# The last norm and rotation: the rotation table built by rank on 32 partitions and spread by on-chip transfers

**Profiler page.** One profiled execution on the slowest core, in us unless ns is written; L12 is line 12 of the kernel. 1 busy time (PEld: TensorE's weight loads), 2 busy tenths in 40 slices (PEclk: granted clock), 3 DMA queues, 4 the chain that ended last, 5 costly groups with the idle time before them and its releaser, 6 DMA issues.

```text
span 75.1 us, 2081 instructions
## 1 busy us (share of the span) xinstructions
PE 66.6 (89%) x476; PEld 57.5 (77%) x476; DVE 49.0 (65%) x177; ACT 46.1 (61%) x153; POOL 45.3 (60%) x146
## 2 busy tenths in 40 slices
PE   4999999999899999999999999999999999992000
PEld 4975578769599999999999999975446999991000
DVE  4998867854651274778777777766753096988920
ACT  0251669939699655677677665633738498697400
POOL 5991487456146277678888695442490075779870
PEclk9999999999999999999999999999999999999965
DMA  0591499854871538365343560000000000011132
GB/s 1 168 195 18 92 353 366 309 145 146 235 223 16 161 126 228 127 151 168 105 128 140 140 153 4 4 0 0 0 0 0 9 0 0 9 42 46 35 79 70
DMA packets 7923, 7.86 MB, mean 105 GB/s; under 512 B 1990, under 2 KB 5032, under 8 KB 7912
## 3 DMA queue, kind: packets, MB, share of 16 engines
q1 hardware_dynamic: 7156, 7.38, 33.5%
q10 hardware_dynamic: 660, 0.16, 1.1%
q0 software_dynamic: 96, 0.20, 0.9%
HBM read 7.21 MB, written 0.52 MB: 103 GB/s over the span
## 4 chain that ended last, share of the span: by engine, by line
PE 77%; DVE 5%; POOL 5%; ACT 4%; issue 3%; DVEq 2%
PE bank L576 17%; PE bank L591 17%; PE bank L620 8%; PE bank L457 6%; PE bank L470 3%; PE bank L501 3%; POOL out_x L1255 3%; PE bank L506 2%; PE bank L588 2%; PE bank L599 2%; PE bank L625 2%; PE bank L626 2%; PE bank L464 1%; ACT y_a L793 1%; PE bank L538 1%
## 5 line engine op out<-in xcount | busy, mean ns | idle before, releaser
L745 ACT ACTIVATE hT<-bank,vecT 128x128 f32<-128x128 f32 x56 | 16.2, 368 | 8.0 <-PE bank L576 8.0
L591 PE MATMUL bank<-wo,hT 128*128 x112 | 14.8, 275 | 0.0
L576 PE MATMUL bank<-xs,wi_st 128*128 128x128 f32 x112 | 14.7, 276 | 0.0
L591 PEld LDWEIGHTS bank<-wo,hT 128*128 128x128 f32 x112 | 13.7, 192 | 0.0
L576 PEld LDWEIGHTS bank<-xs,wi_st 128*128 128x128 f32 x112 | 13.5, 192 | 0.0
L1206 POOL COPY xs<-x1T 128x32 f32 x54 | 8.9, 209 | 3.4 <-ACT x1T L735 2.4
L779 ACT ACTIVATE h<-bank,vecT 128x512 f32<-128x512 f32 (+1 forms) x13 | 7.5, 589 | 4.5 <-PE bank L620 3.2
L1217 POOL TENSOR_TENSOR rstd<-vpe,mhalf 128x1 f32<-128x1 f32 x14 | 8.1, 575 | 1.2
L982 DVE TENSOR_SCALAR z<-bank,mv,rstd 128x128 f32<-128x128 f32 x14 | 5.7, 410 | 4.1 <-POOL rstd L1217 1.9
L1216 POOL TENSOR_SCALAR vpe<-mv 128x1 f32<-128x1 f32 x14 | 3.2, 226 | 8.4 <-DVE mv L975 8.4
L457 PE MATMUL bank<-busy 128*128 128x128 f32 x38 | 7.1, 346 | 1.1 <-DVE busy L838 1.1
(11 more groups left out here) (191 smaller groups left out, 139.8 us busy)
## 6 DMA issues: line engine op xcount, KB each, us to landing
wi_st<-in_L_cond_Wi SPq DMA_DIRECT2D x14, 256.0 KB, 2.9
x_tok<-in_x SPq DMA_DIRECT2D x2, 256.0 KB, 4.0
out_x<-y SPq DMA_DIRECT2D x15, 16.0 KB
w<-in_L_cond_w_sr SPq DMA_DIRECT2D x1, 128.0 KB, 3.5
w2s<-in_L_cond_w_sr SPq DMA_DIRECT2D x1, 128.0 KB, 3.1
out_x<-y ACTq DMA_DIRECT2D x5, 16.0 KB
ew<-in_L_cond_expert_W ACTq DMA_DIRECT2D x1, 64.0 KB, 3.3
up_rows<-in_L_cond_up_W SPq DMA_DIRECT2D x1, 64.0 KB, 3.8
```

The costliest lines, as they stand in the source:

```text
L576: last = T.matmul(up_chunk(w, c), wi_st[:, w % 3, c * P:(c + 1) * P], xs[:, w % NXS, :], start=True, stop=True)
L591: last = T.matmul(o, hT[:, w % 2, c * P:(c + 1) * P], wo[:, bass.ds(e, 1), c, :], start=False, stop=(c == NC1 - 1))
L745: last = V.activation(hT[:, w % 2, c * P:(c + 1) * P], up_chunk(w, c), ACT.Gelu, bias=vecT[:, bass.ds(e * NC1 + (R_BI + c), 1)])
```

**Starting point.**

- time, median of 3: 76.46 us (75.76 to 76.84)
- profiled execution: 76.83 us, its span 75.1 us
- TensorE: busy 66.6 us, 89% of the span
- VectorE: 49.0 us, 65%
- ScalarE: 46.1 us, 61%
- GpSimd: 45.3 us, 60%
- chain that ended last: PE 77%, DVE 5%, POOL 5%, ACT 4%, issue 3%

**Reference program.**

```python
x = L0(x, id0)   # adapter, one of 16 experts, LayerNorm
x = L1(x, id1)   # gelu MLP 128->512->128, one of 8 experts, LayerNorm
y = x + branch(x, id2)        # L2: one of three small MLPs
z = (y - mean(y)) * rsqrt(var(y) + 1e-5) * gamma + beta
# L3, theta and phi of the sequence; z in fours
out = [z0*ct + z1*st, -z0*st + z1*ct, z2*cp + z3*sp, -z2*sp + z3*cp]
```

**Change tried.** Gamma, beta and the signed sines and cosines are multiplied together once, on 32 partitions (one for each rank), into `turn_r` of three rows of 128: gamma times cosines, gamma times sines, and the rotated beta. VectorE does this in passes 3, 4 and 5 of the L1 loop. Then SyncE copies each rank's 1.5 KB row to the 32 partitions of its sequence with one transfer, 32 transfers in all, four behind each Wi load from window 6 on. At the end VectorE multiplies a tile by both tables in one instruction of 256 columns, adds the halves with neighbours swapped, and scales by the root and adds the beta in a third; ScalarE has no part in the rotation any more. Tile 4 and tile 5 become groups of their own in separate banks, GpSimd adds tile 5, and tile 7 is stored two and two sequences by SyncE and ScalarE instead of three and one. Earlier in the kernel VectorE computes `spread_o` ahead of the L0 statistics, and reads its first block numbers after the L0 affine step and not before it.

```diff
-GROUPS_2 = ((0, 1), (2, 3), (4, 5), (6,), (7,))
+GROUPS_2 = ((0, 1), (2, 3), (4,), (5,), (6,), (7,))
-LAST_BANK = (7, 0, 6, 2, 3)
+LAST_BANK = (7, 0, 6, 1, 2, 3)
+POOL_SUMS = (5,)
-SP_ROWS = {0: range(BT), 2: range(BT), 3: range(BT), 7: range(BT - 1)}
-ACT_ROWS = {4: range(BT), 7: range(BT - 1, BT)}
+SP_ROWS = {0: range(BT), 2: range(BT), 3: range(BT), 7: range(BT // 2)}
+ACT_ROWS = {4: range(BT), 7: range(BT // 2, BT)}
...
@@ SyncE
-            with sp.Fori(0, (NW - 5) // 3) as i:
-                for k in range(3):
-                    e = window_expert(ENG.SP, i * 3 + (5 + k))
-                    sp.wait_ge(up_done, i * 6 + 2 * (3 + k))
-                    load_wi(e, (5 + k) % 3)
+            for w in range(5, NW):
+                e = window_expert(ENG.SP, w)
+                sp.wait_ge(up_done, 2 * (w - 2))
+                load_wi(e, w % 3)
+                if w >= NW - NT:
+                    if w == NW - NT:
+                        sp.wait_ge(turn_r_ready, 1)
+                    t = w - (NW - NT)
+                    for r in range(BT):
+                        b = BT * t + r
+                        sp.dma_start(turn[r * S:(r + 1) * S, t, :, :], turn_r[b:b + 1, None, :, :].to_broadcast([1, S, 3, D])
+                                     ).then_inc(turn_ready, 16)
...
@@ VectorE, ahead of and in the L1 loop
-            blocks = window_blocks(ENG.DVE, 0)
-            dve.wait_ge(tile_consts, 1)
-            dve.wait_ge(order_c_ready, 1)
-            V.scalar_tensor_tensor(spread_o[:, :], tile_less_rank[:, :], order_c[:, 0:1], of_tile[:, :], ALU.add, ALU.mult
-                                   ).then_inc(spread_o_ready, 1)
...
+            blocks = window_blocks(ENG.DVE, 0)
...
+            def table_steps(n):
+
+                if n == 0:
+                    dve.wait_ge(ld_rows, 32)
+                    dve.wait_ge(sines_r_ready, 1)
+                    for k in range(2):
+                        V.tensor_tensor(fours(turn_r[:, k, :]), fours(g2r), angles(4 * k), ALU.mult)
+                elif n == 1:
+                    for k, dst in enumerate((turn_r[:, 2, :], be_sin)):
+                        last = V.tensor_tensor(fours(dst), fours(be2r), angles(4 * k), ALU.mult)
+                    made.append(step(last))
+                else:
+                    after(made[0])
+                    V.tensor_tensor(turn_r[:, 2, :].rearrange("b (m f) -> b m f", f=2),
+                                    turn_r[:, 2, :].rearrange("b (m f) -> b m f", f=2),
+                                    swapped(be_sin), ALU.add).then_inc(turn_r_ready, 1)
...
                 if w + 1 < NW:
                     residual(w + 1, blocks[w + 1][0])
+                if 3 <= w < 6:
+                    table_steps(w - 3)
                 if w >= 1:
                     normalize(w - 1)
...
@@ VectorE, the end
+            def l2_turn(g):
...
+                    last = V.tensor_tensor(parts[:, t, :, :], tile2(t)[:, None, :].to_broadcast([P, 2, D]),
+                                           turn[:, t, 0:2, :], ALU.mult)
...
+            def l2_norm(g):
...
+                    V.scalar_tensor_tensor(y[:, t, :], total[:, t, :], rstd[:, t:t + 1], turn[:, t, 2, :],
+                                           ALU.mult, ALU.add).then_inc(y_ready, 1)
...
@@ GpSimd, the end
             scatter_tile(1)
-            for g in (2, 3, 4):
+            rstd_of(L0_SUMS + 2, GROUPS_2[2])
+            rstd_of(L0_SUMS + 3, GROUPS_2[3])
+            sum_tile(5)
+            for g in (4, 5):
                 rstd_of(L0_SUMS + g, GROUPS_2[g])
```

More of the change, by code:

```diff
@@ L71 @@
 GROUPS_0 = ((0, 2, 4, 6), (5, 7), (1, 3))
-GROUPS_2 = ((0, 1), (2, 3), (4, 5), (6,), (7,))
-LAST_BANK = (7, 0, 6, 2, 3)
-POOL_SINES = 0
-POOL_SUM = 2
+GROUPS_2 = ((0, 1), (2, 3), (4,), (5,), (6,), (7,))
+LAST_BANK = (7, 0, 6, 1, 2, 3)
+POOL_SUMS = (5,)
 L0_BANK = (4, 3, 5)
@@ L82 @@
             (1, 4, QUARTERS[1]), (1, 0, QUARTERS[1]), (1, 1, QUARTERS[1])]
-QUARTER_OF = (0, 0, 1, 2, 2)
-SP_ROWS = {0: range(BT), 2: range(BT), 3: range(BT), 7: range(BT - 1)}
-ACT_ROWS = {4: range(BT), 7: range(BT - 1, BT)}
-Y_COUNT = {0: 1, 1: 2, 2: 3, 3: 4, 6: 5, 7: 6}
+QUARTER_OF = (0, 0, 1, 1, 2, 2)
+SP_ROWS = {0: range(BT), 2: range(BT), 3: range(BT), 7: range(BT // 2)}
+ACT_ROWS = {4: range(BT), 7: range(BT // 2, BT)}
 def conditional_layers(nc, x, idx_domain, idx_expert, idx_cond, theta, phi,
@@ L216, in conditional_layers @@
         h3 = sb("h3", [P, 2, HC])
[L217 to L222, removed]
+        g2r = sb("g2r", [B, D])
+        be2r = sb("be2r", [B, D])
+        turn_r = sb("turn_r", [B, 3, D])
+        turn = sb("turn", [P, NT, 3, D])
+        be_sin = sb("be_sin", [B, D])
+        parts = sb("parts", [P, NT, 2, D])
+        total = sb("total", [P, NT, D])
         y = sb("y", [P, NT, D])
@@ L275, in conditional_layers @@
         scattered, order_c_ready = sem("scattered"), sem("order_c_ready")
-        z2_ready, yb_ready, yb_dve_ready, y_ready, y_pool_ready = (
-            sem("z2_ready"), sem("yb_ready"), sem("yb_dve_ready"), sem("y_ready"), sem("y_pool_ready"))
-        ya_ready = sem("ya_ready")
+        turn_r_ready, turn_ready = sem("turn_r_ready"), sem("turn_ready")
+        y_ready = sem("y_ready")
+        parts_ready, total_ready = sem("parts_ready"), sem("total_ready")
         w_sum_ready, w_mean_ready = sem("w_sum_ready"), sem("w_mean_ready")
@@ L361, in store_tile, with fours, angles, swapped @@
                 queue.dma_start(out_rows[bass.ds(c, S), :], y[r * S:(r + 1) * S, t, :]).then_inc(stored, 16)
[L363 to L377, removed]
+        def fours(v):
+            return v.rearrange("b (q f) -> b q f", f=4)
+        def angles(k):
+            return sines_r[:, None, k:k + 4].to_broadcast([B, D // 4, 4])
+        def swapped(v):
+            return v.rearrange("p (m f) -> p m f", f=2)[:, :, ::-1]
         x_view = x.rearrange("(t r) s d -> (r s) t d", r=BT)
@@ L430, in _ @@
             for dst, v in ((g2r, g2), (be2r, be2)):
-                sp.dma_start(dst[:, :], everywhere(v, P)).then_inc(ld_rows, 16)
+                sp.dma_start(dst[:, :], everywhere(v, B)).then_inc(ld_rows, 16)
             e = window_expert(ENG.SP, 4)
@@ L434, in _ @@
             load_wi(e, 1)
-            with sp.Fori(0, (NW - 5) // 3) as i:
-                for k in range(3):
-                    e = window_expert(ENG.SP, i * 3 + (5 + k))
-                    sp.wait_ge(up_done, i * 6 + 2 * (3 + k))
-                    load_wi(e, (5 + k) % 3)
+            for w in range(5, NW):
[10 more added lines that the diff above has]
+                                     ).then_inc(turn_ready, 16)
             order = {t: tile_rows(ENG.SP, t, rows) for t, rows in SP_ROWS.items()}
             for t, rows in SP_ROWS.items():
-                sp.wait_ge(y_ready, Y_COUNT[t])
+                sp.wait_ge(y_ready, t + 1)
                 store_tile(sp, t, rows, order[t])
@@ L632, in last_layer @@
                 pe.wait_ge(w_last_ready, 1)
+                if LAST_BANK[g] == L2_BANK[1, 4]:
+                    pe.wait_ge(l2_gelu, L2_ORDER.index((1, 4, QUARTERS[1])) + 1)
                 for t in GROUPS_2[g]:
@@ L708, in _ @@
                          ang[:, 0:2, None].to_broadcast([B, 2, 2]), ACT.Sin)
-            V.activation(sines[:, 4:8:2], ang[:, 2:4], ACT.Sin)
-            V.activation(sines[:, 5:8:2], ang[:, 2:4], ACT.Sin, scale=-1.0).then_inc(sines_ready, 1)
+            V.activation(sines[:, 5:8:2], ang[:, 2:4], ACT.Sin)
+            V.activation(sines[:, 4:8:2], ang[:, 2:4], ACT.Sin, scale=-1.0).then_inc(sines_ready, 1)
             def squares_0(g):
@@ L786, in l2_squares @@
                 last.then_inc(sumsq_ready, 1)
[L788 to L795, removed]
             for n in range(7):
@@ L801, in _ @@
                 l2_gelu_of(n)
-            l2_cosines(0)
             l2_squares(1)
@@ L805, in _ @@
                 l2_gelu_of(n)
-            l2_cosines(1)
-            for g in (2, 3, 4):
+            order = {t: tile_rows(ENG.Activation, t, rows) for t, rows in ACT_ROWS.items()}
+            for g in range(2, len(GROUPS_2)):
                 l2_squares(g)
[L809 to L815, removed]
+            for t, rows in ACT_ROWS.items():
+                act.wait_ge(y_ready, t + 1)
+                store_tile(act, t, rows, order[t])
         @block.vector
@@ L926, in _ @@
                             slot_of[:, None, :].to_broadcast([B, NW, BT]), ALU.is_equal).then_inc(slot_ready, 1)
+            dve.wait_ge(tile_consts, 1)
+            dve.wait_ge(order_c_ready, 1)
+            V.scalar_tensor_tensor(spread_o[:, :], tile_less_rank[:, :], order_c[:, 0:1], of_tile[:, :], ALU.add, ALU.mult
+                                   ).then_inc(spread_o_ready, 1)
             dve.wait_ge(o0_psum, 2)
@@ L999, in add_last_bias @@
                                 ALU.add).then_inc(x2r_ready, 1)
+            made = []
+            def table_steps(n):
[13 more added lines that the diff above has]
```

(73 more changed lines are left out.)

**Outcome.** The changed kernel takes 111.7 us (median of 10 runs, 108.8 to 113.4 seen), the one before 76.44 us (10 runs). The ratio is 1.44, with a 95% interval from 1.423 to 1.457; it compares the faster executions of both kernels alone, where the two medians give 1.46. The prediction was 80.0 us with a range from 77.9 to 82.0: the direction was right and the size far too small, 3.6 us forecast against 35.3 measured.

A forecast was written before the change was run, and what follows sets the result against it. TensorE was taken to bound the L1 loop. From 76.46 us, plus 4.2 (stall) and 0.8 (clock), minus 1.0 (end) and 0.4 (number reads), the sum was 80.1 us; predicted 80.0 us, range 77.9 to 82.0.

The forecast's parts named there:

- A wait for the table stands in front of the Wi load of window 7: L1 loop, SyncE's queue: the load is issued only after turn_r, estimated complete at 35.3 us, and four table transfers.
- Four issues take 1.3 us in all: SyncE's queue ahead of window 7's Wi load: four transfer issues at 0.29 us each take 1.3 us with gaps.
- Later windows keep up, five issues in 2 us: L1 loop after window 7: five issues per window, about 1.7 us of queue time in 2 us, should keep up.
- The transfers cost only their issues, and a Wi load still lands after 2.9 us: L1 loop: window 7's Wi load needs 2.9 us behind the four issues and lands at about 39.5 us.
- The stall at window 7 would be 4.2 us: L1 loop: TensorE wants Wi at 35.26 us, it lands at about 39.5, so TensorE stands still some 4.2 us.
- The clock may fall, 0.8 us: TensorE's clock: a stall of 4 us may touch it, for which 0.8 us is added.
- The end gains 1.0 us: End of the kernel: tile 7 complete near 70.6 us, before 71.76; GpSimd's last scatter moves less, gain about 1.0 us.
- The moved number reads gain 0.4 us: Ahead of the L1 loop: VectorE's moved number reads give about 0.4 us.

**Why the prediction was wrong.**

The main cause of the loss is how the rotation table is spread: each of 32 transfers reads one 1.5 KB row of one SBUF partition 32 times over, with 16 DMA engines at once. A packet of 1.5 KB took a median of 799 ns. With the same transfers reading 32 partitions instead, one row each, it took 80 ns and the kernel 89.05 us where the changed kernel takes 111.7. Without any transfer it took 74.92 us. The 36.8 us between 74.92 and 111.7 divide so, by runs each of which adds one step (single runs but for the first and the last, and not all on one chip; the kernel before took 75.9 to 76.4 us beside them, so the split is good to some tenths):

| step | kernel, us | cost, us |
|---|---|---|
| no transfers, all else changed | 74.92 | |
| 32 transfers that read 32 partitions each, no wait for the table | 83.67 | 8.8 |
| and SyncE waits for the table in front of a Wi load | 89.05 | 5.4 |
| and each reads one partition 32 times (the change) | 111.7 | 22.6 |

Of the last step, 18.1 us stand in SyncE's queue by the time that it issues the last Wi load; the landing of that load adds 2.2 us and TensorE's clock behind it 2.6. What the prediction reckoned with, the wait and the issues, is 14.2 of the 36.8 us, and even that it put at 4.2. So the direction was right, and the larger part of the loss came from a cause that the prediction did not name.

Point by point:

- **A wait for the table stands in front of the Wi load of window 7: right.** I estimated that the table would be complete at 35.3 us on the old time base; the first transfer was issued at 33.42 us in a run whose L1 loop began 1.6 us earlier. The wait costs 5.4 us by the runs.
- **Four issues take 1.3 us in all: wrong, the first step that failed.** I took 0.29 us from small loads of SyncE. An issue of these transfers had a median of 0.592 us in the changed kernel and 0.590 with fast packets, and four took 2.5 to 3.9 us and 2.4 to 3.0 us.
- **Later windows keep up, five issues in 2 us: wrong, by the same number.** Five issues and a register load take 3.3 us even when the packets are fast, and TensorE needs a window each 2.0 us. In the run without the wait, the queue alone delayed the Wi loads of windows 8 to 13, and the kernel took 83.67 us. The sum had nothing for these windows; in the changed kernel TensorE waited another 16.8 us for Wi after the stall at window 7.
- **The transfers cost only their issues, and a Wi load still lands after 2.9 us: wrong, and the step that mattered.** I never asked how fast the transfers themselves could run: their own time was a term put at nothing, and they took 50.7 us. Moved behind every Wi load they still held the kernel at 101.58 us, with TensorE waiting 20.0 us for VectorE and VectorE 25.9 us for the table. In the changed kernel Wi landed after 2.7 to 5.0 us. More than that, the register load that fetches the next expert's number took SyncE a median of 2.2 us and not 0.27. It accounts for most of the step from 3.46 to 5.86 us between Wi loads: 1.9 of the 2.4 us are the register load, 0.5 are issues (3.07 against 2.57 us for four, means of the six steps).
- **The stall at window 7 would be 4.2 us: mis-sized.** It was 5.8 us with fast packets (transfers that read 32 partitions) and 9.6 us in the changed kernel, where the register load behind the first four transfers took 4.18 us.
- **The clock may fall, 0.8 us: the direction was right, the size too small.** TensorE's granted clock was 0.50, its lower level of 1.2 GHz, from 40 to 52 us; the engine stood still for 9.6 us up to 43.14. Its busy time grew from 66.6 to 76.7 us for the same matmuls. In the loop SyncE set the pace: a window took some 4.2 us even at the lower level, and the Wi loads came 5.86 us apart. Behind the last Wi load nothing hides the clock, and there TensorE took 23.7 us at a granted clock of 0.87 for what took 21.1 us at 1.00 when the transfers read 32 partitions: 2.6 us.
- **The end gains 1.0 us: right.** From TensorE's last matmul to the end of the span it is 5.9 us, and was 7.0, so 1.1 us less. With all transfers left out it is 5.9 us too, and GpSimd's powers and scatters are then the last links.
- **The moved number reads gain 0.4 us: right in size.** Without transfers the L1 loop began 0.9 us earlier than in the kernel before (21.2 and 22.1 us), of which 0.5 us stood already at TensorE's products of layer 0 (15.37 and 15.86 us), ahead of the changed code. Which of the steps moved on VectorE gave the other 0.4 us wasn't tried.

Why one partition is slow: sixteen engines that each hold a packet for 799 ns move 16 times 1536 bytes in that time, 31 GB/s, and 1.57 MB in 50.7 us are 31 GB/s as well. With the transfers one behind the other, after all Wi loads, it was 36.5 GB/s (1.57 MB in 43.1 us). An engine's read of such a row is not slow in itself: 153 of the 1024 packets of the changed kernel took at most 70 ns, about the 65 ns of a row from HBM. So the numbers read as engines that queue for one source. Four neighbouring partitions did not widen it: 26.5 GB/s while four engines read, and 125.04 us for the kernel. With thirty-two partitions a packet took a tenth of the time. That is what one way out, shared by the neighbours, would give.

The Trainium skill, "SBUF — State Buffer", section "Door 1: The DMA port swizzle", states that a transfer's rate depends on how many of 16 ports its partitions reach, that four neighbouring partitions lie on one port, and that partitions 0 to 3 gave 27.6 GB/s. The run with four source partitions agrees, with 26.5 GB/s; the 31 and 36.5 GB/s from one partition lie above that figure, and there the measurement decides. By the 27.2 GB/s for a port that the Trainium skill gives there, 1.57 MB through one port at a time would be an estimated 58 us; the trace has 50.7 us. Such an estimate would have stood against the 16 us that the transfers had in the loop, eight windows of 2 us.

The Trainium skill, "DMA: Bandwidth & Descriptors", section "Rules for kernel authors", adds that the slowest dimension longer than one of an access pattern sets how many engines a transfer uses, so an outermost one of 4 confines it to at most 4. The trace of the run with four source partitions agrees: beside its 32 rows each transfer has 4 further packets, where it has 16 in the changed kernel.

What stays open: why the register loads get slow. They were slow on four engines' queues while 16 DMA engines waited at one partition (medians of 1.1 to 2.4 us against about 0.3), at 0.77 us on SyncE's queue alone when 4 engines waited, and normal when none did. Which path they share wasn't tried. Open too is why an issue gets longer in a crowd: the same transfers had a median of 0.59 us with a register load and a Wi load behind every four and 1.18 us back to back. Of the 8.8 us of the transfers without wait and without queueing, 7.6 us are TensorE's waits for Wi loads that were issued late, and those landed after a median of 2.9 us, as without transfers; no run tried fewer issues for the same bytes.

**What to carry to other kernels.**

Size a transfer by its source too: a row that was broadcast out of one SBUF partition left at 31 to 36.5 GB/s with 16 engines on it, and four neighbouring partitions gave 24 GB/s with 4 engines, so multiply the bytes by the number of copies and compare that time with the stage it must fit in. An issue queue is an engine of its own: read the cost of an issue from a transfer of the same shape and add it up for each round of the loop, before a load on the critical path is put behind it. A wait in the queue that feeds TensorE delays every load behind it, even if it is met only once.

**What the runs showed of the hardware that I had not expected.**

- One SBUF partition read by all DMA engines: packets of 1.5 KB took 799 ns, against 65 ns from HBM and 80 ns from 32 partitions.
- The same crowding slowed register loads from SBUF on the queues of SyncE, TensorE, ScalarE and GpSimd: from about 0.3 us to medians of 1.1 to 2.4 us, and to 5.1 us for one load on ScalarE's queue when the transfers stood behind all Wi loads. In that run TensorE, whose matmuls wait for an expert's number, stood still 3.3 us for one of 4.3 us.
- Reading one HBM row 32 times over cost no more than reading 32 SBUF partitions: 89.04 and 89.05 us.
- An issue's time was not fixed by its shape: the same 48 KB from one partition took a median of 592 ns with a register load and a Wi load behind every four transfers and 1179 ns back to back. With four source partitions and 4 engines it was 1302 ns, so what the smaller number of engines adds isn't shown.
